# Regrouping context parts and transposed heads in self-attention, and moving the context's low halves to GpSimd

### What does this kernel compute?

```python
x = layernorm(x + self_attention(x))            # 32 heads of 16, causal, ALiBi, 256 tokens
x = layernorm(x + cross_attention(x, context))  # 32 query heads of 128, 8 key/value heads,
                                                # keys and values from concat([context, x])
x = layernorm(x + grouped_ffn(x))               # 16 heads of 32 -> 128 -> 32, GELU, permuted features

# cross-attention, keys and values:
kv = concatenate([context, latents], axis=1)    # 512 context rows and 256 latents
k = rms_norm(kv @ Wk);  v = kv @ Wv
```

### What was edited?

In each group of four heads the context parts stand in twos: one transposed head before the first two parts, two behind them, and one more before the next scores. The first group has three parts instead of four, and the last three instead of two. All four context low halves are GpSimd's; the first waits until VectorE has made the low halves of the self-attention keys. They have a semaphore of their own. The order of the start changes: ScalarE and GpSimd do context and value weight tiles in another interleaving with `E`. The reduction of a key unit (`KR`) goes one transposed head further behind its `KV`.

```diff
--- before.py
+++ after.py
@@ -71,8 +71,7 @@
 SPLITS = [l for l, (what, _) in enumerate(LOADS) if what in ("wv", "wq", "wk", "ctx", "K", "V")]
 CONTEXT = LOADS.index(("ctx", 0))
 WEIGHTS = [l for l in SPLITS if l != CONTEXT]
-CONTEXT_ON_POOL = (2, 3)
-ON_VECTOR = 4
+ON_VECTOR = 3
 RING = (4, 7)
 
 
@@ -80,10 +79,9 @@
 
     order = [("VP", 0)] + [("S", 0)] + [("VP", i) for i in range(1, KT)]
     order += [("CH", i) for i in range(KT)]
-    order += [("CL", i) for i in (2, 3)]
-    order += [("E", 0), ("E", 1), ("WS", (FIRST_WEIGHTS, 0)), ("E", 2), ("WS", (FIRST_WEIGHTS, 1)), ("E", 3),
-              ("CL", 0), ("CL", 1), ("WS", (FIRST_WEIGHTS, 2)), ("VB", 0), ("S", QUAD), ("T", 0), ("T", 1),
-              ("WS", (FIRST_WEIGHTS, 3))]
+    order += [("CL", 0), ("CL", 1), ("WS", (FIRST_WEIGHTS, 0)), ("E", 0), ("E", 1), ("WS", (FIRST_WEIGHTS, 1)), ("CL", 2),
+              ("E", 2), ("WS", (FIRST_WEIGHTS, 2)), ("E", 3), ("CL", 3), ("WS", (FIRST_WEIGHTS, 3)), ("VB", 0), ("S", QUAD),
+              ("T", 0), ("T", 1)]
 
     def units(chosen, *between):
 
@@ -107,21 +105,20 @@
         u, k = parts.pop(0)
         order.append(("part", (u, k)))
         if k == KT - 1:
-            left.extend([("KV", u), ("VL" if UNITS[u][1] == "V" else "KR", u)])
+            left.extend([("KV", u), ("VL", u)] if UNITS[u][1] == "V" else [("KV", u), None, ("KR", u)])
 
     def turned(j):
 
         order.append(("T", j))
-        if left:
-            order.append(left.pop(0))
+        step = left.pop(0) if left else None
+        if step:
+            order.append(step)
 
     def key_weights(*pieces):
         order.extend(("WS", (LOADS.index(("K", 0)), i)) for i in pieces)
 
     for c in range(1, NQ):
         j, early, pair = c * QUAD, c < 4, c >= 2 and c % 2 == 0
-        if early:
-            a_part()
         if c == NQ - 1:
             order.append(("PC", c // 2 - 1))
         order.append(("E", j))
@@ -131,17 +128,19 @@
         if c >= 3 and c % 2:
             order.append(("PA", c // 2 - 1))
         turned(j - 2)
-        a_part()
-        turned(j - 1)
         if pair:
             order.append(("R", c // 2 - 1))
+        a_part()
+        a_part()
         order.append(("E", j + 2))
-        a_part()
+        turned(j - 1)
+        turned(j)
         order.append(("E", j + 3))
         if c == 1:
             order.append(("XB", 0))
-        turned(j)
-        if c < NQ - 1:
+        if early:
+            a_part()
+        if c > 1:
             a_part()
         turned(j + 1)
         if c + 1 < NQ:
@@ -149,7 +148,7 @@
         if pair:
             order.append(("PV", c // 2 - 1))
         key_weights(*{1: (0,), 2: (1,), 3: (2,), 4: (3,)}.get(c, ()))
-    order += left
+    order += [step for step in left if step]
     order += [("part", a) for a in parts] + [("KV", 5), ("KT", 4), ("part", (6, 0)), ("KR", 5), ("part", (6, 1)), ("T", SA_HEADS - 2),
                                              ("Y", (0, 0)), ("T", SA_HEADS - 1), ("R", PAIRS - 1), ("part", (6, 2)), ("part", (6, 3)),
                                              ("KV", 6), ("PV", PAIRS - 1), ("PC", PAIRS - 1), ("PA", PAIRS - 1), ("KT", 5), ("part", (7, 0)), ("KR", 6),
@@ -365,7 +364,7 @@
         up_in, down_in, out_stored = t.sem("up_in"), t.sem("down_in"), t.sem("out_stored")
         const, mask, zeros, awake = t.sem("const_made"), t.sem("mask_made"), t.sem("zeros_made"), t.sem("awake")
         xt_ps, xt_hi, xt_lo = t.sem("xt_ps"), t.sem("xt_hi"), t.sem("xt_lo")
-        w_his, c_his, lo_vector, lo_pool = t.sem("w_his"), t.sem("c_his"), t.sem("w_los_vector"), t.sem("w_los_pool")
+        w_his, c_his, c_los, lo_vector, lo_pool = t.sem("w_his"), t.sem("c_his"), t.sem("c_los"), t.sem("w_los_vector"), t.sem("w_los_pool")
         col_ps, col_out, nw_made = t.sem("col_ps"), t.sem("col_out"), t.sem("nw_made")
         v_ps, v_out, qk_ps = t.sem("v_ps"), t.sem("v_out"), t.sem("qk_ps")
         q_firsts, k_firsts = t.sem("q_firsts"), t.sem("k_firsts")
@@ -406,25 +405,17 @@
             else:
                 eng.wait_ge(slot_in[slot], 16 * (turn - (slot < IN_PIECES - SLOTS)))
 
-        def context_in(eng, i):
-
-            if i in CONTEXT_ON_POOL:
-                eng.wait_ge(lo_pool, CONTEXT_ON_POOL.index(i) + 1)
-            else:
-                eng.wait_ge(lo_vector, KT * (ON_VECTOR - 1) + i + 1)
-
         def consumed(eng, l):
 
             what, h = LOADS[l]
             if l in SPLITS:
                 n = SPLITS.index(l)
                 if l == CONTEXT:
-                    context_in(eng, 1)
-                    context_in(eng, KT - 1)
+                    eng.wait_ge(c_los, KT)
                 elif n < ON_VECTOR:
                     eng.wait_ge(lo_vector, KT * (n + 1))
                 else:
-                    eng.wait_ge(lo_pool, len(CONTEXT_ON_POOL) + KT * (n + 1 - ON_VECTOR))
+                    eng.wait_ge(lo_pool, KT * (n - ON_VECTOR))
             elif what == "proj":
                 eng.wait_ge(y_ps, TT)
             elif what == "Q":
@@ -628,10 +619,12 @@
                                             .to_broadcast([P, GRP, HD]), ALU.mult).then_inc(q_nrm_made, 1)
                 elif what == "WS":
                     split_lo(*a)
-                elif what == "CL" and a in CONTEXT_ON_POOL:
+                elif what == "CL":
                     pool.wait_ge(c_his, a + 1)
+                    if a == 0:
+                        pool.wait_ge(kt_los, 2 * KT)
                     nc.gpsimd.tensor_tensor(cT_lo[:, a, :], staged[:, CONTEXT % SLOTS, a, :], f32(cT_hi[:, a, :]), ALU.subtract)\
-                        .then_inc(lo_pool, 1)
+                        .then_inc(c_los, 1)
                 elif what == "PB":
 
                     if a == 0:
@@ -837,10 +830,7 @@
                                             ALU.mult).then_inc(mask, 1)
 
             def split_lo(l, i):
-                if l == CONTEXT:
-                    dve.wait_ge(c_his, i + 1)
-                else:
-                    dve.wait_ge(w_his, KT * WEIGHTS.index(l) + i + 1)
+                dve.wait_ge(w_his, KT * WEIGHTS.index(l) + i + 1)
                 hi, lo = split_to(l, i)
                 nc.vector.tensor_tensor(lo, as_written(staged[:, l % SLOTS, i, :], lo), as_written(f32(hi), lo),
                                         ALU.subtract).then_inc(lo_vector, 1)
@@ -913,8 +903,6 @@
                         nc.vector.tensor_tensor_reduce(out=s_sb[:, i, b:e], in0=bank[:, i, b:e], in1=rel[:, rel0:S],
                                                        scale=SLOPES[h], scalar=3e38, op0=ALU.add, op1=ALU.min,
                                                        accum_out=nm[:, c % 2, i, qt:qt + 1]).then_inc(s_out if qt else s_half, 1)
-                elif what == "CL" and a not in CONTEXT_ON_POOL:
-                    split_lo(CONTEXT, a)
                 elif what == "VB":
                     values_biased()
                 elif what == "R":
@@ -1169,10 +1157,10 @@
                     if n >= CT:
                         ring_emptied(pe, "XT", n - CT)
                 load = SPLITS.index(LOADS.index((kind, group)))
-                pe.wait_ge(lo_pool, len(CONTEXT_ON_POOL) + KT * (load - ON_VECTOR) + i + 1)
+                pe.wait_ge(lo_pool, KT * (load - ON_VECTOR - 1) + i + 1)
 
                 if u == 0:
-                    context_in(pe, i)
+                    pe.wait_ge(c_los, i + 1)
                 rows = (cT_hi[:, i, tokens(n)], cT_lo[:, i, tokens(n)]) if n < CT else \
                     (xT_hi[:, i, tokens(n - CT)], xT_lo[:, i, tokens(n - CT)])
                 last = three_passes(nc, bank[:, unit_bank(u), :], *rows, kv_w[kind][0][:, i, :], kv_w[kind][1][:, i, :],
```

### What does the profiler show before the change?

One profiled execution on the slowest core, in us unless ns is written; L12 is line 12 of the kernel. 1 busy time (PEld: TensorE's weight loads), 2 busy tenths in 40 slices (PEclk: granted clock), 3 DMA queues, 4 the chain that ended last, 5 costly groups with the idle time before them and its releaser, 6 DMA issues.

```text
span 236.1 us, 4467 instructions; the slowest of 8 cores (234.4 to 236.1 us)
## 1 busy us (share of the span) xinstructions
PE 225.0 (95%) x1555; PEld 169.3 (72%) x1555; DVE 137.6 (58%) x385; ACT 129.3 (55%) x318; POOL 89.1 (38%) x116
## 2 busy tenths in 40 slices
PE   7999989999979999999999999999999999999990
PEld 7998758777756666475967766888886586966860
DVE  2789999797794466465754552333333465654422
ACT  2689698798863333664755653134543374555130
POOL 6006595232033235493084030333335158272000
PEclk9999999999999999999999999999999999999997
DMA  6998999202300023077886599500000549400000
GB/s 116 292 247 236 311 262 256 80 1 64 118 3 0 1 60 122 0 196 263 205 229 175 133 232 340 190 0 0 0 0 29 107 139 232 167 0 0 3 4 22
DMA packets 17762, 28.55 MB, mean 121 GB/s; under 512 B 3646, under 2 KB 4300, under 8 KB 17740
## 3 DMA queue, kind: packets, MB, share of 16 engines
q1 hardware_dynamic: 17660, 28.19, 43.1%
q10 hardware_dynamic: 80, 0.07, 0.1%
HBM read 28.12 MB, written 0.13 MB: 120 GB/s over the span
## 4 chain that ended last, share of the span: by engine, by line
PE 71%; DVE 8%; ACT 7%; issue 7%; DMA 3%; SPq 2%; POOL 1%; POOLq 0%; DVEq 0%; ACTq 0%
PE bank L252 11%; PE bank L254 10%; PE bank L253 10%; PE bank L1281 8%; PE bank L1258 6%; PE bank L1325 6%; PE bank L1289 4%; DMA staged<-in_w_attn 3%; PE bank L1227 3%; ACT s_self L707 2%; PE bank L1217 2%; PE bank L1195 2%; DVE s_self L913 2%; PE bank L1203 2%; SPq L519 1%
## 5 line engine op out<-in xcount | busy, mean ns | idle before, releaser
L707 ACT ACTIVATE s_self<-s_self,nm_self 128x128 f32<-128x128 f32 x64 | 28.3, 444 | 9.0 <-DVE nm_self L913 8.6
L613 POOL TENSOR_TENSOR k_inv<-k_ms,minus_half 128x4 f32<-128x4 f32 x12 | 12.1, 1011 | 46.7 <-DVE k_ms L949 46.4
L999 DVE TENSOR_REDUCE x_nm<-bank 128x1 f32<-128x768 f32 x16 | 15.3, 954 | 11.8 <-PE bank L1281 11.6
L1019 DVE TENSOR_TENSOR pT_lo<-bank,pT_hi 128x512 fp32r<-128x512 f32 x24 | 15.8, 684 | 9.2 <-ACT pT_hi L782 8.7
L958 DVE SCALAR_TENSOR_TENSOR k_lo<-bank,norm_weights,k_hi 128x512 fp32r<-128x512 f32 x12 | 9.0, 749 | 17.4 <-ACT k_hi L744 17.4
L782 ACT ACTIVATE pT_hi<-bank 128x512 fp32r<-128x512 f32 x24 | 13.6, 598 | 9.9 <-PE bank L1289 9.5
L913 DVE CUSTOM_DVE_ANT_0 s_self<-bank,distance 128x128 f32<-128x128 f32 x64 | 18.7, 349 | 0.5 <-PE bank L1146 0.2
L773 ACT ACTIVATE prob<-bank,x_nm 128x768 f32<-128x768 f32 x16 | 14.4, 902 | 6.1 <-DVE x_nm L999 6.0
L744 ACT ACTIVATE k_hi<-bank,norm_weights 128x512 fp32r<-128x512 f32 x12 | 8.2, 687 | 16.7 <-PE bank L1217 16.6
L1195 PE MATMUL bank<-ident,s_self 128*128 128x128 f32 x96 | 15.7, 275 | 1.4 <-DVE attended L939 1.3
L1195 PEld LDWEIGHTS bank<-ident,s_self 128*128 128x128 f32 x96 | 11.7, 140 | 6.7 <-DVE attended L939 2.0
(11 more groups left out here) (244 smaller groups left out, 620.3 us busy)
## 6 DMA issues: line engine op xcount, KB each, us to landing
staged<-in_Wq SPq DMA_DIRECT2D x8, 1024.0 KB, 11.1
staged<-in_Wo SPq DMA_DIRECT2D x8, 1024.0 KB, 9.7
staged<-in_w_attn SPq DMA_DIRECT2D x12, 256.0 KB, 6.8
staged<-in_Wk SPq DMA_DIRECT2D x2, 1024.0 KB, 10.7
staged<-in_ctxT SPq DMA_DIRECT2D x4, 256.0 KB, 11.7
staged<-in_Wv SPq DMA_DIRECT2D x4, 256.0 KB, 13.3
staged<-in_w_proj SPq DMA_DIRECT2D x1, 1024.0 KB, 16.1
staged<-in_Wv SPq DMA_DIRECT2D x1, 1024.0 KB, 7.0
```

Of the source, the lines that this page charges most:

```text
L707: nc.scalar.activation(s_sb[:, i, b:e], s_sb[:, i, b:e], ACT.Exp, bias=nm[:, c % 2, i, qt:qt + 1], scale=-1.0, accum_out=rsum[:, c % 4, i, ...
L999: nc.vector.tensor_reduce(xnm[:, n % 4:n % 4 + 1], bank[:, 2 * tt:2 * tt + 2, 0:HALF], AX.XY, ALU.min)\
L1019: nc.vector.tensor_tensor(pT_lo[:, 2 * p:2 * p + 2, :], bank[:, ring_bank(what, a), :].rearrange("p (a r) -> p a r", a=2), f32(pT_hi[:, 2 ...
```

### How long did it take before?

| what | value |
| --- | --- |
| time, median of 3 runs | 238.59 us (238.44 to 239.06) |
| the profiled execution: its time, its span | 237.89 us, 236.1 us |
| busy share of the span: PE, PEld, DVE, ACT, POOL | 95%, 72%, 58%, 55%, 38% |
| PE, DVE, POOL busy from 20 to 35 us | 13.87, 14.96, 12.10 us of 15 |
| PE, DVE, POOL busy from 35 to 42 us | 7.00, 6.15, 3.39 us of 7 |
| PE, DVE, POOL busy from 66 to 72 us | 4.55, 4.70, 2.07 us of 6 |
| copy of a transposed head (L936, DVE) | 24 on the page, mean 551 ns |
| transpose of a head's block (L1195, PE) | 96, mean 275 ns |
| granted TensorE clock from 20 to 100 us | 1.00 |

### What was expected?

From 24 to 72 us TensorE was taken as nearly always busy, VectorE close behind, GpSimd setting the start of context parts. Terms -0.6 - 0.3 - 1.26 + 0.9 + 0.5 = -0.8 us gave 237.8 us, range 236.5 to 239.2.

### What happened to the run time?

Slower: a run takes 2.1% more time than it did.

| | before | after |
| --- | --- | --- |
| time, median | 238.78 us | 244.29 us |
| lowest | 238.44 us | 242.81 us |
| ratio after to before | | 1.0207, 95% interval 1.0179 to 1.0234 |
| profiled execution: time, span of its slowest core | 237.89, 236.1 us | 244.29, 242.4 us |
| median of the cores' spans, die 0 and die 1 | 235.1, 235.7 us | 239.6, 239.9 us |

The change made the kernel slower by 2.1%, where 0.3% faster was forecast. The median time is that of runs side by side; a few in which one die ran at a lower clock are left out of the ratio. The page of after has the same work in a longer span: PE's busy time stayed (225.0 before, 224.6 us after), and the idle time before the transposes (L1195 before, L1183 after) went from 1.4 to 2.8 us, that before VectorE's copies (L936, now L924) from 1.6 to 4.9 us.

A forecast was written before the change was run, and what follows sets the result against it.

The forecast's parts named there:

- I charge 0.5 us over the groups: Groups of four heads: VectorE has one copy of 0.55 us, not two, while new scores are made; 0.5 us loss.
- The strongest slower way: Each group's scores wait for VectorE's fourth reduction behind two copies: 0.4 us in six groups, start's gain lost, 239.8 us.
- I book 0.6 us of gain: Start: VectorE sheds about 0.9 us and two context halves; scores run 1.4 us ahead, one part put off; 0.6 us gain.
- 0.3 us of gain: Context parts in twos: nine parts save 0.09 us each, seven doubled transposes give some back; 0.3 us gain.
- give 0.9 of the 1.26 us back: Last group: a transpose's 1.26 us wait for VectorE's attended product vanishes, but waiting for later normalised keys costs 0.9 us.

### Why was the prediction wrong?

**The main cause.** VectorE's step that takes the low half of a finished value unit (four context parts of the values) out of PSUM came to stand directly ahead of the group's fourth score reduction, and ScalarE's high half, which it needs, behind the third head's exponentials. In the kernel before, this low half stood ahead of the third reduction in three groups and behind the fourth in one, and its high half was ready. Now VectorE stood 0.74, 0.40 and 0.72 us for it in the first three of four groups of the profiled core (in the fourth not at all) and worked 0.60 us on it each time, the next group's scores came late by that, and TensorE stood 1.08, 0.71, 1.75 and 0.92 us before them. With nothing but this low half moved one transposed head later, the ratio to the kernel before fell from 1.0207 (1.0179 to 1.0234) to 1.0055 (1.0035 to 1.0076). With the kernel before changed in nothing but the place of a value unit's two halves, both directly ahead of the fourth reduction, it rose to 1.0463 (1.0437 to 1.0488). The Trainium skill, "PSUM — Partial Sum Buffer", section "Engine vs sequencer instructions", says that the queues of ScalarE, VectorE and GpSimd are strictly first in, first out. The trace agrees with it: at 39.4 us the fourth head's scores lay ready and VectorE idled 0.74 us at the step in front of them.

**The step that failed: "I charge 0.5 us over the groups".** The prediction priced the groups by VectorE having one copy less to do while new scores are made, and overlooked that the units' steps are handed out from a queue, one behind each transposed head. With two transposed heads before the fourth reduction, both steps of a value unit come before it. From the third to the eighth group's scores, with the same seventeen parts in between, the changed kernel took 32.0 us and the kernel before 27.3 us: 4.7 us where 0.5 were charged. With the low half moved away it took 27.9 us, so 4.2 of them go (32.04 less 27.88).

**The strongest slower way was half right.** It had the fourth reduction stand behind two copies of 1.1 us. That is real, but small: with the reduction moved ahead of the second copy as well, the ratio was 1.0015 (1.0002 to 1.0027), 0.4% below the run with only the low half moved. The low half stands one transposed head sooner here than there, so 0.4% is the most that the second copy can have. The prediction named the right wait and the smaller of its two causes. It gave 239.8 us, but by its own terms (238.6 less 0.3 and 1.26, plus 0.9, plus six times 0.4, and no gain at the start) the sum is 240.3 us.

**The start, "I book 0.6 us of gain".** Its pieces came, but not on every core: the low half of the last keys took 1.51 to 1.53 us on five cores of the kernel before and 0.47 us on the other three, and the change brings 0.47 us on all eight. The same five cores stood 0.71 to 0.73 us before the first context part, for VectorE's biased values, and that wait is gone too. The second group's scores could start when TensorE was ready, and on the median core the third group's scores came 1.25 us sooner, less a part of 0.78 us that was put off. But the new start alone, in the old groups, was slower: ratio 1.0084 (1.0055 to 1.0113). In the new groups with the old start, run on the same chip, only two cores of eight had the long step, so there may have been less to gain on that chip. Two things were missed. The fourth part of the first group then waits 0.33 to 1.18 us for GpSimd, on seven cores of eight. And ScalarE makes the second V weight tile's high half ahead of the third head's exponentials, where the first tile's stood before: in each of the five profiled kernels with the new start, some core stood for that transfer (up to 2.53, 2.27, 0.37, 1.71 and 2.92 us), in the three with the old start none over 0.22 us. The time is that of the slowest core, so one late core sets it. How much of the 2.1% this is was not run by itself.

**Pairing, "0.3 us of gain".** It can't be read from the time of the full change. With the fourth reduction moved ahead of the second copy, from the third to the eighth group's scores it took 27.1 us against 27.3 before, with the same seventeen parts: single groups came up to 0.5 us sooner and the last one 0.4 us later. So pairs cost nothing once VectorE's order suits them, and 0.2 of the 0.3 us may be theirs; no run had the pairs alone.

**The last group, "give 0.9 of the 1.26 us back".** The mechanism was as told: the wait for the attended product is gone, and the key transpose waits 1.73 us for GpSimd's normalised keys, since the key reduction now starts behind two more heads. From the last scores to that transpose it took 8.48 us against 7.72, with one context part of 0.7 to 0.8 us more in it. So about all of the 1.26 us was given back.

**The clock.** Behind a 1.75 us wait for scores the profiled core ran from 54 to 60 us at a granted clock of 0.72, between the two levels of 1.2 and 2.4 GHz in the mean of the stretch, and lost 1.1 us against a core that stayed at 1.00. The prediction had no term for it. Two of the eight cores had it in the changed kernel, none in the kernel before, four with the new groups and the old start. As all eight had the wait, why these two is open.

### What carries over to other kernels?

When an order of work is changed for one engine, write down the new order of every other engine around the step that releases the next round, and look for steps that wait for a third engine. Here TensorE's order was harmless (ratio 1.0015 once VectorE's suited it), and one low half in front of a reduction cost 1.5%. Steps handed out from a queue "behind each such step" move when those steps move, though no line of the diff names their place. A load's consumer put ahead of an urgent step of the same engine is to be judged by the core on which that load lands last.

### What did the runs show of the hardware?

GpSimd and VectorE, both with operands in SBUF, held each other up in the kernel before, and which of them lost depended on who began first. On five cores GpSimd's first context low half began 0.03 to 0.06 us ahead of VectorE's low half of the last keys, and that step took 1.51 to 1.53 us. Core 1:

```profile
23.75 2.73 POOL L633 TENSOR_TENSOR cT_lo<-staged,cT_hi 128x512 fp32r<-128x512 f32 x2 [0.80 <-ACT cT_hi L671]
...
23.80 1.52 DVE L872 SCALAR_TENSOR_TENSOR kT_odd_lo<-pT_self,odd,kT_odd_hi 128x256 fp32r<-128x256 f32 x1
```

On the other three VectorE began first and took 0.47 us. Where the two overlapped most (cores 0 and 3), GpSimd's first half took 1.54 and 1.57 us instead of 1.29. Core 0:

```profile
23.58 0.47 DVE L872 SCALAR_TENSOR_TENSOR kT_odd_lo<-pT_self,odd,kT_odd_hi 128x256 fp32r<-128x256 f32 x1
...
23.66 2.79 POOL L633 TENSOR_TENSOR cT_lo<-staged,cT_hi 128x512 fp32r<-128x512 f32 x2 [0.94 <-ACT cT_hi L671]
```

The five cores began the third group's scores at 34.73 to 35.39 us, the three at 33.77 to 34.09 us. In the changed kernel, with the two in turn, the step took 0.47 us on every core:

```profile
23.58 0.47 DVE L862 SCALAR_TENSOR_TENSOR kT_odd_lo<-pT_self,odd,kT_odd_hi 128x256 fp32r<-128x256 f32 x1
...
24.20 2.55 POOL L626 TENSOR_TENSOR cT_lo<-staged,cT_hi 128x512 fp32r<-128x512 f32 x2 [1.48 <-DVE kT_odd_lo L862]
```

The Trainium skill, "Trainium Architecture — The Big Picture", section "What this means for kernel authors", calls the port pair that VectorE and GpSimd share an exclusive lock and not a split of bandwidth. The 1.53 us, 0.47 and a wait of 1.06, agree with that, while the score reductions, which read PSUM, kept their durations (0.28 and 0.41 us) beside GpSimd's halves.

TensorE's clock can fall on some cores only. In the changed kernel all eight cores waited 1.74 to 1.77 us for the same scores; from 54 to 60 us two of them then had a granted clock of 0.72 and six 1.00. The two had been busy 4.23 and 4.57 us of the 6 us before, the six 4.23 to 4.26 us, so that share doesn't tell them apart. In the old order with the moved halves, waits of 1.3 to 2.2 us in four groups were followed by lower clocks on all eight.
